# Gathered Q rows as fp32 turned two tiles at a time, P rows and second layer split over the array's halves, and four index sets loaded ahead

### What does this kernel compute?

```python
def _L0_gnn_ref(x, edge_index, edge_attr, W1, b1, W2, b2, W3, b3, W4, b4):
    j_idx, i_idx = edge_index[0], edge_index[1]
    x_j, x_i = x[j_idx], x[i_idx]
    msg = jnp.concatenate([x_i, x_j - x_i], axis=-1)
    h = jax.nn.relu(msg @ W1 + b1)
    h = jax.nn.relu(h @ W2 + b2)
    h = jax.nn.relu(h @ W3 + b3)
    m = h @ W4 + b4
    s = jax.ops.segment_sum(m, i_idx, num_segments=N_NODES)
    cnt = jax.ops.segment_sum(jnp.ones((m.shape[0],), m.dtype), i_idx, num_segments=N_NODES)
    return s / jnp.maximum(cnt, 1.0)[:, None]

def _L1_gnn_ref(x, edge_index):
    ...
    for _ in range(10):
        msg = w[:, None] * out[col]
        out = segment_sum(msg, row) * 0.9 + x * 0.1
    return out / gamma

def reference(x, src, dst, ...):
    edge_index = jnp.stack([src, dst])
    h = jnp.maximum(_layernorm(x, axis=-1), 0.0)
    x = x + _L0_gnn_ref(h, edge_index, ...)
    h = jnp.maximum(_layernorm(x, axis=-1), 0.0)
    return x + _L1_gnn_ref(h, edge_index)
```

### What was edited?

The Q table is kept as one fp32 row of 64 per node (256 bytes where three bf16 parts took 384) and stored straight from the first copy out of PSUM; only P is still split into parts. A gathered pair of tiles is turned by one fp32 matmul against an fp32 identity, two tiles side by side on 128 partitions, where four tiles took twelve bf16 matmuls into 64 partitions. So the first layer's output lies as 128 x 256 in place of 64 x 512: the two P windows go to the two halves of the columns of the array, and the second layer reads the two halves with two matmuls of 64 rows and 256 columns into two PSUM banks; W2 is there twice. The third layer's output shares a bank with one of them. The index sets of batches 0 to 3 are loaded before the loop, the P table is stored before the clears of the count matrix are issued, and the flag that lets the engines into the loop is set after the last P part.

```diff
...
-        q_tab = dram("q_tab", (SCOLS, PARTS * HID), BF16)
+        q_tab = dram("q_tab", (SCOLS, HID), F32)
...
-        w2s = sb("w2s", [HID, HID2], F32)
+        w2s = sb("w2s", [2 * HID, HID2], F32)
...
-        gat = r.take(SLOTS * TILES * PARTS * HID // 2).bitcast(BF16).rearrange("p (s j k n) -> p s j k n", s=SLOTS, j=TILES, k=PARTS)
+        r = Region(work[:, 0:7600 - P])
+        gat = r.take(SLOTS * TILES * HID).rearrange("p (s c u n) -> p s c u n", s=SLOTS, c=2, u=2)
...
-        h1s = r.take(BATCH)[0:HID]
+        h1s = r.take(BATCH // 2)
...
-        pq = r.take(BLOCKS * PARTS * HID).bitcast(BF16).rearrange("p (h b k f) -> p h b k f", h=2, k=PARTS, f=HID)
+        r = Region(work[:, 0:7600 - P])
+        qf = r.take(BLOCKS * HID).rearrange("p (b f) -> p b f", f=HID)
+        pp = r.take(BLOCKS * PARTS * HID // 2).bitcast(BF16).rearrange("p (b k f) -> p b k f", k=PARTS, f=HID)
...
-        H1, H2, H3, CP = banks[0:2], banks[2], banks[3], banks[6:8]
+        H1, H2, H3, CP = banks[0:2], psum[:, 2:4, 0:BATCH // 2], psum[:, 2, BATCH // 2:], banks[6:8]
...
-        HALVES = [(h, n) for h in range(2) for n in range(7)]
...
-            def store_table(table, h, lo, hi, landed_at):
-
-                sp.dma_start(table[lo * P:hi * P, :].rearrange("(b p) c -> p b c", p=P),
-                             pq[:, h, lo:hi, :, :].rearrange("p b k f -> p b (k f)")).then_inc(landed_at, 16)
-
+            def store_table(table, rows, lo, hi, landed_at):
+
+                sp.dma_start(table[lo * P:hi * P, :].rearrange("(b p) c -> p b c", p=P), rows[:, lo:hi, :]).then_inc(landed_at, 16)
+
+            sp.wait_ge(s_evac, PQ_AT + 4)
+            store_table(q_tab, qf, 0, 16, s_qtab)
             sp.wait_ge(s_idxd, 16)
-            load_indices(0, 0)
-            load_indices(1, 1)
-            sp.wait_ge(s_pq2, 4)
-            store_table(q_tab, 0, 0, 16, s_qtab)
+            for q in range(SLOTS):
+                load_indices(q, q)
+            sp.wait_ge(s_evac, PQ_AT + 7)
+            store_table(q_tab, qf, 16, BLOCKS, s_qtab)
             sp.wait_ge(s_pq2, 7)
-            store_table(q_tab, 0, 16, BLOCKS, s_qtab)
+            prows = pp[:, :, :, :].rearrange("p b k f -> p b (k f)")
+            store_table(p_tab, prows, 0, 16, s_ptab)
+            store_table(p_tab, prows, 16, BLOCKS, s_ptab)
             sp.wait_ge(s_clear0, 1)
             sp.dma_start(sT[0:80, :], C[0:80, 0:2 * SCOLS].bitcast(F32)).then_inc(s_clears, 16)
             sp.dma_start(C[0:64, T0:TA].bitcast(F32), C[0:64, 0:2 * SCOLS].bitcast(F32)).then_inc(s_clears, 16)
-            sp.wait_ge(s_pq2, 11)
-            store_table(p_tab, 1, 0, 16, s_ptab)
-            sp.wait_ge(s_pq2, 14)
-            store_table(p_tab, 1, 16, BLOCKS, s_ptab)
             sp.wait_ge(s_tab, 16)
             sp.wait_ge(s_rel, 32)
...
-                    load(i, i % 2, (i + 2) % SLOTS)
+                    load(i, i % 2, (i + 2) % SLOTS if i >= 2 else None)
...
-                    G.indirect_dma_start(out=gat[:, q, j, :, :].rearrange("p k f -> p (k f)"), out_offset=None, in_=q_tab,
+                    G.indirect_dma_start(out=gat[:, q, j % 2, j // 2, :], out_offset=None, in_=q_tab,
...
-            def first_part(h, n):
-
-                k = len(groups(n))
-                A.activation(part(h, n, 0), half_of(banks[(PQ_AT + n) % 8], h, k), ACT.Copy).then_inc(s_evac, 1)
-
-            def second_part(i):
-
-                h, n = HALVES[i]
-                act.wait_ge(s_pqr, i + 1)
-                A.activation(part(h, n, 1), residue(i, len(groups(n))), ACT.Copy).then_inc(s_pq1, 1)
+            def second_part(n):
+
+                act.wait_ge(s_pqr, n + 1)
...
+                A.activation(part(n, 1), residue(n), ACT.Copy).then_inc(s_pq1, 1)
...
-                    first_part(0, n)
+                    k = len(groups(n))
+                    A.activation(qf[:, 4 * n:4 * n + k, :], half_of(bank, 0, k), ACT.Copy)
+                    A.activation(part(n, 0), half_of(bank, 1, k), ACT.Copy).then_inc(s_evac, 1)
                     if n:
                         second_part(n - 1)
                     if n == 6:
-                        for i in range(7, 14):
-                            first_part(*HALVES[i])
-                            second_part(i - 1)
-                        second_part(13)
+                        second_part(n)
...
-                A.activation(h1s, H1[s][0:HID, :], ACT.Relu).then_inc(h1_out, 1)
+                A.activation(h1s, H1[s][:, 0:BATCH // 2], ACT.Relu).then_inc(h1_out, 1)
...
-                A.activation(h2s, H2, ACT.Relu, bias=b2c[:, 0:1]).then_inc(h2_out, 1)
+                A.activation(h2s.rearrange("p (u e) -> p u e", u=2), H2, ACT.Relu, bias=b2c[:, 0:1]).then_inc(h2_out, 1)
...
-            act.wait_ge(s_evac, PRE + 7)
+            act.wait_ge(s_evac, PRE)
...
-            def third_part(i):
-                h, n = HALVES[i]
-                dve.wait_ge(s_pq1, i + 1)
-                V.tensor_tensor(part(h, n, 2), residue(i, len(groups(n))), part(h, n, 1), ALU.subtract).then_inc(s_pq2, 1)
-
-            for i, (h, n) in enumerate(HALVES):
-                dve.wait_ge(s_evac, PQ_AT + i + 1)
-                if i >= 2:
-                    dve.wait_ge(s_pq2, i - 1)
-                V.tensor_tensor(residue(i, len(groups(n))), half_of(banks[(PQ_AT + n) % 8], h, len(groups(n))), part(h, n, 0), ALU.subtract).then_inc(s_pqr, 1)
-                if i:
-                    third_part(i - 1)
-                if i == 7:
-                    dve.wait_ge(s_tab, 16)
-                    V.tensor_reduce(flags[:, 0:1], tab[:, :].rearrange("o (g c) -> o g c", c=TABC)[:, :, 3], AX.X, ALU.max).then_inc(flag_set, 1)
-            third_part(13)
+            def third_part(n):
+                k = len(groups(n))
+                dve.wait_ge(s_pq1, n + 1)
+                V.tensor_tensor(part(n, 2), residue(n), part(n, 1), ALU.subtract).then_inc(s_pq2, 1)
+
+            for n in range(7):
+                k = len(groups(n))
+                f = FILLS.index(("pq", n))
+                dve.wait_ge(s_evac, f + 1)
+                if n >= 2:
+                    dve.wait_ge(s_pq2, n - 1)
+                V.tensor_tensor(residue(n), half_of(banks[f % 8], 1, k), part(n, 0), ALU.subtract).then_inc(s_pqr, 1)
+                if n:
+                    third_part(n - 1)
+            third_part(6)
+            dve.wait_ge(s_tab, 16)
+            V.tensor_reduce(flags[:, 0:1], tab[:, :].rearrange("o (g c) -> o g c", c=TABC)[:, :, 3], AX.X, ALU.max).then_inc(flag_set, 1)
...
             def rows_q(bank, q, start):
 
-                for j in range(TILES):
-                    for k in range(PARTS):
-                        last = T.matmul(bank[0:HID, j * P:(j + 1) * P], gat[:, q, j, k, :], identb[:, :],
-                                        start=start and j == 0 and k == 0, stop=not start, skip_group_check=True)
+                for c in range(2):
+                    last = T.matmul(bank[:, c * P:(c + 1) * P], gat[:, q, c, :, :].rearrange("p u f -> p (u f)"), ident,
+                                    start=start and c == 0, stop=not start, skip_group_check=True)
+                return last
+
+            def rows_p(bank, s, u, windows, start):
+
+                return T.matmul(bank[u * HID:(u + 1) * HID, 0:BATCH // 2], windows, ohT[:, s, u * 256:(u + 1) * 256],
+                                start=start, stop=False, skip_group_check=True)
+
+            def second_layer():
+
+                for u in range(2):
+                    h = slice(u * HID, (u + 1) * HID)
+                    last = T.matmul(H2[:, u, :], w2s[h, :], h1s[h, :], start=True, stop=True)
                 return last
 
...
                 for u in range(2):
-                    h = slice(u * 256, u * 256 + 256)
-                    T.matmul(H1[s][0:HID, h], pw[:, s, u, :], ohT[:, s, h], start=u == 0, stop=False, skip_group_check=True)
+                    rows_p(H1[s], s, u, pw[:, s, u, :], True)
                 pe.wait_ge(landed[q], lands)
                 rows_q(H1[s], q, False).then_inc(h1_done, 1)
...
                 pe.wait_ge(h1_out, i + 1)
                 if later(i, 1):
                     pe.wait_ge(h2_out, i)
-                T.matmul(H2, w2s[:, :], h1s, start=True, stop=True).then_inc(h2_done, 1)
+                    pe.wait_ge(h3_out, i)
+                second_layer().then_inc(h2_done, 1)
...
```

More of the change, by code:

```diff
@@ L111, in build @@
         work = sb("work", [P, 7600], F32)
+        ident = work[:, 7600 - P:7600]
         flags = sb("flags", [1, 2], I32)
@@ L115, in build @@
         gidx = work[:, 1520:1520 + 5 * TILES].bitcast(I32).rearrange("p (c j) -> p c j", j=TILES)
-        r = Region(work[:, :])
-        gat = r.take(SLOTS * TILES * PARTS * HID // 2).bitcast(BF16).rearrange("p (s j k n) -> p s j k n", s=SLOTS, j=TILES, k=PARTS)
+        r = Region(work[:, 0:7600 - P])
+        gat = r.take(SLOTS * TILES * HID).rearrange("p (s c u n) -> p s c u n", s=SLOTS, c=2, u=2)
```

(55 more changed lines are left out.)

### What did one profiled run look like?

The page is one execution under the profiler, slowest core; times in us unless marked ns, Lnnn a source line. Parts: engine busy times, 40 slices in busy tenths (PEclk is TensorE's granted clock), DMA queues, the critical chain, the costliest instruction groups (busy, mean ns, idle before and its releaser), DMA issues.

```text
span 1407.7 us, 45194 instructions
## 1 busy us (share of the span) xinstructions
PE 1311.6 (93%) x15139; PEld 942.8 (67%) x15139; DVE 953.5 (68%) x2695; ACT 630.6 (45%) x1084; POOL 806.9 (57%) x819
## 2 busy tenths in 40 slices
PE   5799999999999999999999999999997899999998
PEld 3466555565566565556665655556655889999998
DVE  8776666666666666666666666666655846676764
ACT  5555555555555555555555555555542810000000
POOL 7677777777777777777777777777750300000000
PEclk8799999999999999999999999999998999999999
DMA  5533333333333333333333333333320000000000
GB/s 122 128 64 62 64 63 62 62 64 62 64 64 62 64 64 62 62 62 64 64 63 64 62 62 63 63 63 64 63 43 13 0 2 3 3 3 3 3 3 15
DMA packets 132435, 71.92 MB, mean 51 GB/s; under 512 B 99760, under 2 KB 118839, under 8 KB 132226
## 3 DMA queue, kind: packets, MB, share of 16 engines
q0 software_dynamic: 25088, 38.59, 14.4%
q1 hardware_dynamic: 106518, 31.84, 11.0%
q10 hardware_dynamic: 764, 0.50, 0.1%
HBM read 64.73 MB, written 4.27 MB: 49 GB/s over the span
## 4 chain that ended last, share of the span: by engine, by line
POOL 34%; PE 25%; issue 16%; DMA 14%; SPq 6%; DVE 3%; ACT 1%; POOLq 0%; DVEq 0%; ACTq 0%
POOL work L481 34%; PE psum L1342 19%; DMA work<-q_tab,idx 8%; SPq L379 5%; DMA idx<-idx_d 5%; PE psum L1191 3%; PE psum L1312 2%; DMA p_tab<-work 1%; DVE work L988 1%; ACT C L656 1%; PE psum L1178 0%; SPq L342 0%; PE psum L1211 0%; PE psum L1159 0%; ACT C L558 0%
## 5 line engine op out<-in xcount | busy, mean ns | idle before, releaser
L481 POOL DMA_INDIRECT work<-q_tab,idx x784 | 764.8, 976 | 250.0 <-issue 210.6
L614 ACT ACTIVATE work<-psum 128x500 bf16<-128x500 f32 x392 | 230.2, 587 | 95.1 <-PE psum L1241 77.7
L835 DVE TENSOR_SCALAR work<-iota_c,key 128x500 bf16<-128x500 f16 x784 | 271.5, 347 | 0.1
L1342 PE MATMUL psum<-sT,C 128*128 128x96 bf16 x6250 | 267.4, 207 | 1.9 <-ACT C L656 1.9
L1342 PEld LDWEIGHTS psum<-sT,C 128*128 128x128 bf16 x6250 | 267.3, 98 | 2.0 <-ACT C L656 2.0
L1241 PE MATMUL psum<-work 128*128 128x500 bf16 x784 | 239.3, 373 | 0.0
L814 DVE TENSOR_TENSOR work<-iota_s,relcol 128x256 f32<-128x256 f16 x196 | 83.3, 425 | 204.2 <-PE psum L1232 204.2
L1218 PE MATMUL psum<-work,w2s 64*128 64x512 f32 x392 | 221.4, 645 | 0.0
L1191 PE MATMUL psum<-identb,work 128*64 128x128 bf16 x2352 | 168.5, 221 | 49.2 <-DMA work<-q_tab,idx 44.7
L1232 PEld LDWEIGHTS psum<-work 128*65 128x65 f32 x1568 | 108.1, 139 | 149.2 <-issue 148.6
L1191 PEld LDWEIGHTS psum<-identb,work 128*64 128x64 bf16 x2352 | 137.6, 110 | 99.9 <-DMA work<-q_tab,idx 99.7
(11 more groups left out here) (155 smaller groups left out, 1003.1 us busy)
## 6 DMA issues: line engine op xcount, KB each, us to landing
work<-rel_d SPq DMA_DIRECT2D x196, 96.0 KB
work<-q_tab,idx POOLq DMA_INDIRECT x784
work<-p_tab SPq DMA_DIRECT2D x392, 12.0 KB
idx<-idx_d SPq DMA_DIRECT2D x196, 2.0 KB
sT<-C SPq DMA_DIRECT2D x1, 1000.0 KB, 10.2
C<-C SPq DMA_DIRECT2D x1, 800.0 KB, 12.0
q_tab<-work SPq DMA_DIRECT2D x1, 768.0 KB, 5.0
p_tab<-work SPq DMA_DIRECT2D x1, 768.0 KB, 13.6
```

The lines of the kernel that those rows point to most:

```text
L481: G.indirect_dma_start(out=gat[:, q, j, :, :].rearrange("p k f -> p (k f)"), out_offset=None, in_=q_tab, in_offset=bass.IndirectOffsetOnAx ...
L614: A.activation(cst[:, u, :], CP[u][:, 0:PCOLS], ACT.Copy).then_inc(cst_made[u], 1)
L835: made = V.tensor_scalar(ohC[:, s, j, :], iota_c[:, :], kcol[:, j:j + 1], None, ALU.is_equal)
L1342: last = T.matmul(banks[n][:, o:o + 3 * FEAT], C[:, b * PITCH + m * P:b * PITCH + (m + 1) * P], y3[tp][:, b, :, :].rearrange("p k f -> p ( ...
```

### What were the times without the change?

| what | value |
|---|---|
| median of 3 runs | 1408.32 us (1406.99 to 1413.34) |
| the profiled execution | 1409.6 us, its span 1407.7 us |
| PE busy, share of the span | 1311.6 us, 93% |
| POOL busy | 806.9 us, 57% |
| DVE busy | 953.5 us, 68% |
| ACT busy | 630.6 us, 45% |
| the gathers (L481), 784 of them | 764.8 us busy, 976 ns each |
| chain that ended last, by engine | POOL 34%, PE 25%, issue 16%, DMA 14%, SPq 6% |

### What was predicted before the run?

GpSimd's gathers were taken to bound the loop, so only the start gains: 10.2 us for two batches, less about 1 us for a wait, plus 0.8 us at the end; 1408.3 - 10 = 1398 us, range 1388 to 1406.

### Did it help?

Run time went up by 2.1%.

The changed kernel took 1439.12 us (1432.68 to 1442.07) against 1407.65 us before: a ratio of 1.021, with a 95% interval of 1.0183 to 1.0238. It is slower, by 1.8 to 2.4%, and the forecast of 1398 us was on the wrong side.

The account below looks back on a forecast made before the run.

Parts of the forecast that it names:

- GpSimd sets the pace of the loop: Edge loop: GpSimd's gathers never really stand still, with only 0.30 us gaps; a batch costs 4 x 1.28 = 5.1 us.
- TensorE's saving turns into a longer wait: Edge loop: TensorE saves 0.3 to 0.9 us a batch, off the path, and waits longer for gathers.
- The start: Before and in the first batches: first gather near 32 us, four batches to 53 us; two batches gained, 10.2 us, less about 1 us.
- The end: After the loop: TensorE's shorter end adds 0.8 us to the gain.
- a gather's time was taken to stay at GpSimd's 976 ns: Edge loop gathers: rows of 256 instead of 384 bytes are still 128 rows in one gather, so 976 ns stays.
- a granted clock of TensorE near 0.8: Edge loop, strongest opposite case: idling lowers TensorE's clock, a batch takes 5.4 us, about 1450 us; slower had chance 0.11.

### Why was the prediction wrong?

**The main cause.** The kernel became 31 us slower because its gathers became longer: from 200 to 1000 us a gather rose from 972 to 1031 ns, and the stretch from the fifth batch to the last gather took 43 us more. They became longer because TensorE's shorter step moved VectorE's one-hot run, the operations that make the one-hot matrices of a batch and start when TensorE lets them, against GpSimd's gathers. So in about three batches of four a gather starts inside the longest of them, a tensor_tensor of 692 ns with both operands in SBUF. Such a gather is held until that operation has ended and ends 0.82 us after it. In the kernel before, gathers held by this operation cost 0.016 us a batch, in the changed one 0.256 us. Both directions were shown. Three matmuls a batch whose product is not read (0.81 us of TensorE), added to the changed kernel, brought the gathers to 973 ns and the kernel to 1400.07 us. The kernel before with eight of the twelve turns of a batch left out (0.85 us of TensorE became 0.44) went to 1029 ns and 1455.22 us with its rows unchanged. Making the 692 ns operation from four short ones took the gathers over 1.3 us away and brought 1419.27 us.

**GpSimd sets the pace of the loop: right.** It was said that GpSimd never stands still in the loop, and in both kernels it shows only its 0.30 us gaps. **TensorE's saving turns into a longer wait: right as far as it went.** What a batch takes beside TensorE's wait for gathered rows fell from 4.58 to 4.18 us, within the 0.3 to 0.9 us estimated, and that wait for rows rose from 0.51 to 1.16 us.

**The start: right, its size a little off.** The prediction put the first gather at 32 us, four batches in one go to 53 us and about 9 us of gain. Measured: 32.24 us, the fifth batch at 55.81 us after a wait of 1.76 us, 7.7 us gained. The end, put at 0.8 us less, gave 2.9 us. With TensorE's step padded, the whole change took 1400.07 us, near the 1398 us predicted, but with work added that the prediction did not have.

**The step that failed: a gather's time was taken to stay at GpSimd's 976 ns.** It rose to 1031 ns, and four gathers a batch over 196 batches make that 43 us where the sum had nothing. It was argued from the rows alone, 128 in a gather before and after, and the rows did not matter. But the gather's time was taken as its own property, while it held a chance of colliding with VectorE that depended on when TensorE let VectorE go. Saving time on an engine off the path was taken to be harmless, but for the clock. The mean of 976 ns beside the 0.94 us of a gather with VectorE idle was the hint: some gathers were being held already. The way to a slower kernel that the prediction named, a granted clock of TensorE near 0.8 that makes TensorE set the pace, is not what happened: TensorE waited 1.16 us a batch for gathers at granted clocks of 0.97 and 0.99 in this loop.

**What the hold is.** The runs show a gather held by the operation that was running when it started. The Trainium skill, "SBUF — State Buffer", section "Who interferes with whom", says that a VectorE instruction with two SBUF inputs contends with a GpSimd instruction that reads SBUF, that the port pair they share is an exclusive lock, and, of VectorE's two-port modes, that whichever issues first has the pair for the whole instruction while the other fully blocks. The same section of the Trainium skill counts tensor_scalar among the operations that can enter those modes. The traces agree where VectorE is first: the gathers, which read their indices from SBUF, end 0.82 us after the end of the tensor_tensor or tensor_scalar that was running when they started. Where the gather is first they do not show VectorE blocked for the whole gather: in the changed kernel the 145 additions of counts that ran inside a gather took 0.42 us, and the others 0.41; for this kernel the measurement stands. No row shows the ports, so that the hold lies there is argued and not shown.

**The first theory fell too.** It blamed the tensor_scalars of 347 ns (VectorE's one-hots that compare one tensor with a scalar), because they lay under the second half of every slow gather. Cutting them from 500 to 4 columns, to 229 ns, left the gathers at 1036 ns and the kernel at 1446.88 us. They do hold gathers, but those that start inside them, at a cost that hardly changed: 0.033 us a batch before and 0.044 in the changed kernel. Making the 692 ns operation from four tensor_scalars of about 0.25 us took the slowest gathers away (none over 1.3 us) and brought 1419.27 us; the rest came back as collisions with the 0.42 us tensor_tensors.

**What stays open.** Why the kernel before keeps its favourable place for hundreds of microseconds while the changed one goes through worse places was not tried. Tensor_scalars of 347 ns held gathers by the same rule as tensor_tensors; whether one unbroken tensor_scalar of some 0.7 us would hold them as long is not shown.

### What carries over to other kernels?

Where GpSimd's gathers set the pace, their length is not a constant: look at each gather beside VectorE's timeline and ask which operation is running as it starts, and how long that one still runs. A faster engine off the path moves everything that it releases, so a saving there can cost time on the path; padding that engine is a quick test. Four operations of about 0.25 us in place of one of 0.69 us took the longest holds away here, and 20 of the 31 us came back.

### What did the runs show of the hardware?

A gather of 128 rows took 0.94 us when VectorE was idle, with rows of 384 bytes as with rows of 256. An operation of VectorE that was well under way when the gather started set its end, 0.82 us after the operation's own: a tensor_tensor with two SBUF operands and a tensor_scalar alike. One that started 0.04 to 0.5 us behind the gather did not, in all but 2 of 1571 cases with a tensor_tensor in the six traces. Both stand in this stretch of the changed kernel:

```profile
299.69 0.34 DVE L828 TENSOR_SCALAR work<-iota_c,key 128x500 bf16<-128x500 f16 x1
299.87 0.98 POOL L480 DMA_INDIRECT work<-q_tab,idx  x1 [0.30 <-issue]
299.98 0.42 DVE L853 TENSOR_TENSOR C<-work,C 128x500 bf16 x1
```

The gather starts 0.18 us into the tensor_scalar and ends 0.82 us after that one's end (300.03). The tensor_tensor starts 0.11 us into the gather and leaves its end alone. A tensor_scalar of 0.34 us that started less than 0.06 us before a gather did not hold it in any of these traces, and was itself drawn out, to as much as 0.38 us.
